# Int8 tiles in the quantised layer of a six-layer network, with its softmax work dealt out anew among the engines

### Which function is being tuned?

```python
def fq(x, s):
    return jnp.clip(ste_round(x / s), -128.0, 127.0) * s

def int_softmax(attn, s):
    x_int = ste_round(attn / s)
    x_int = x_int - jnp.max(x_int, axis=-1, keepdims=True)
    x0_int = jnp.floor(-0.6931 / s)
    x_int = jnp.maximum(x_int, EXP_N * x0_int)          # EXP_N = 30
    q = ste_floor(x_int / x0_int)
    r = x_int - x0_int * q
    z = r + jnp.floor(1.353 / s)
    c_int = jnp.floor(0.344 / (0.3585 * s * s))
    exp_int = ste_floor((z * z + c_int) * jnp.exp2(EXP_N - q))
    exp_sum = jnp.sum(exp_int, axis=-1, keepdims=True)
    factor = ste_floor(2.0 ** 32 / exp_sum)
    out_int = ste_floor(exp_int * factor / 2.0 ** 25)
    return out_int / 2.0 ** 7

x_norm = fq(layernorm(x, g1, beta1), s_n1)
qkv = fq(jnp.einsum('bnc,dc->bnd', x_norm, fq(w_qkv, s_wqkv)) + b_qkv, s_qkv)
...                                                     # 12 heads of 16 channels
attn = int_softmax(fq(jnp.einsum('bhnd,bhmd->bhnm', q, k) * 16 ** -0.5, s_attn), s_attn)
x_attn = jnp.einsum('bhnm,bhmd->bhnd', attn, v)
...
x_attn = fq(jnp.einsum('bnc,dc->bnd', x_attn, fq(w_proj, s_wproj)) + b_proj, s_sv)
x = fq(x + x_attn, s_r1)
x_norm = fq(layernorm(x, g2, beta2), s_n2)
h = fq(gelu(jnp.einsum('bnc,dc->bnd', x_norm, fq(w_fc1, s_wfc1)) + b_fc1), s_act)
h = fq(jnp.einsum('bnd,cd->bnc', h, fq(w_fc2, s_wfc2)) + b_fc2, s_m2)
x = fq(x + h, s_r2)
```

### Which lines change?

Tiles that hold rounded values become int8, and the write to them stands in the place of the two clipping ops and of the added constant; an integer operand is then one copy to bf16. The scores go to three int8 buffers, made two heads ahead. The maximum and the clamp are added up to one offset per row by VectorE, and the differences become two ScalarE ops (Relu with the offset as bias). The weighting moves from ScalarE to GpSimd, the copies of the later batches' heads and the rounding behind the projection of the first three batches from GpSimd to ScalarE, the addition to the stream to VectorE. The factors are made in four ops, spread over two steps, with their intermediate values in PSUM. The preparing of rows and columns for the feed-forward part, one chain at step 22 before, is spread over steps 14 to 27. The constants take some more small ops ahead of the loop.

```diff
-        nh = ctx.sb("q_nh", [CH, 2, T], F16)
+        nh = ctx.sb("q_nh", [CH, 2, T], I8)
...
-        lt = ctx.sb("q_lt", [P, 2, QT, L], F16)
-        nm = ctx.sb("q_nm", [P, 2, QT])
+        LT = 3
+        GROUP = NH // 2
+        lt = ctx.sb("q_lt", [P, LT, QT, L], I8)
+        nm = ctx.sb("q_nm", [P, 4, QT, 2])
+        off = ctx.sb("q_off", [P, 4, QT])
...
+        ratios = ps[:, 7, 0:GROUP * QT]
+        over = ps[:, 7, GROUP * QT:2 * GROUP * QT]
...
             @block.gpsimd
-                def clip(h):
-                    pool.wait_ge(shifted, h + 1)
-                    both = lt[:, h % 2, :, :].rearrange("p q k -> p (q k)")
-                    pool.tensor_scalar(both, both, CENTRE + 127.0, CENTRE - 128.0, ALU.min, ALU.max).then_inc(clipped, 1)
...
+                def weigh(p):
+                    if p % GROUP == 0:
+                        pool.wait_ge(factor, p // GROUP + 1)
+                    if p >= 2:
+                        pool.wait_ge(turned, p - 1)
+                    for q in range(QT):
+                        pool.tensor_scalar(pi[:, p % 2, q, :], ex[:, p % NH, q, :], fac[:, p % NH, q:q + 1], FLOOR,
+                                           ALU.mult, ALU.add).then_inc(prob, 1)
...
+                def exponent(h):
                     pool.wait_ge(quot, h + 1)
                     if h >= 3:
                         pool.wait_ge(expd, (h - 2) * QT)
                     pool.tensor_scalar(e2[:, h % 3, :, :].rearrange("p q k -> p (q k)"), qi[:, h % 2, :], -128.0,
-                                       (127 + EXP_N + CENTRE) * 128.0, ALU.mult, ALU.add).then_inc(expo, 1)
...
+                                       (127 - 2 + CENTRE) * 128.0, ALU.mult, ALU.add).then_inc(expo, 1)
+
+                pool.wait_ge(constants, 1)
+                for h in range(HEADS + LAG):
+                    if h >= LAG:
+                        weigh(h - LAG)
+                    if 1 <= h <= HEADS:
+                        exponent(h - 1)
+                    if h < HEADS:
+                        quotient(h)
...
             @block.vector
-                    integers(nT[:, c, at], nh[:, c, at], nh[:, c, at], n_part, n + 1, n_ready)
+                    v.tensor_copy(nT[:, c, at], nh[:, c, at]).then_inc(n_ready, 1)
...
-                    integers(qk[:, at:at + BANK], qh[:, n % 4, :], qh[:, n % 4, :], q_part, n + 1, qk_ready)
+                    v.tensor_copy(qk[:, at:at + BANK], qh[:, n % 4, :]).then_inc(qk_ready, 1)
...
-                def start(h):
-
-                    v.wait_ge(clipped, h + 1)
-                    v.tensor_reduce(nm[:, h % 2, :], lt[:, h % 2, :, :], AX.X, ALU.max, negate=True).then_inc(negmax, 1)
+                def maximum(h):
+
+                    v.wait_ge(shifted, h + 1)
+                    v.tensor_reduce(nm[:, h % 4, :, 0], lt[:, h % LT, :, :], AX.X, ALU.max, negate=True).then_inc(negmax, 1)
+
+                def from_clamp(h):
+
                     v.wait_ge(negmax, h + 1)
-                    if h >= 2:
-                        v.wait_ge(rest, h - 1)
-                    for q in range(QT):
-                        v.tensor_scalar(xi[:, h % 2, q, :], lt[:, h % 2, q, :], nm[:, h % 2, q:q + 1], k(K_CLAMP), ALU.add,
-                                        ALU.max).then_inc(diff, 1)
+                    if h >= 4:
+                        v.wait_ge(diff, (h - 3) * QT)
+                    v.tensor_reduce(off[:, h % 4, :], nm[:, h % 4, :, :], AX.X, ALU.add).then_inc(offset, 1)
...
                 def factors(j):
 
-                    v.wait_ge(expd, (j + 1) * GROUP * QT)
+                    v.wait_ge(ratio, 3 * j + 3)
                     if j >= 2:
                         v.wait_ge(prob, (j - 1) * GROUP * QT)
...
+                    v.tensor_tensor(group(fac, j), f1[:, :], over, ALU.subtract).then_inc(factor, 1)
...
                 for n in range(STEPS):
-                    if n < HEADS:
-                        start(n)
+                    j, part = divmod(n - 8, GROUP)
+                    fresh = n >= 8 and part == 0 and j < HEADS // GROUP
+                    if n + 1 < HEADS:
+                        maximum(n + 1)
+                    if fresh:
+                        nearest(j)
                     if 0 <= n - LAG - 1 < HEADS:
                         take_turned(n - LAG - 1)
+                    if fresh:
+                        above(j)
                     if 0 <= n - 2 < HEADS:
-                        exponential(n - 2)
+                        exponential(n - 2, 0)
+                    if n + 1 < HEADS:
+                        from_clamp(n + 1)
+                    if fresh:
+                        factors(j)
+                    if 0 <= n - 2 < HEADS:
+                        exponential(n - 2, 1)
                         if (n - 2) % GROUP == GROUP - 1:
-                            factors((n - 2) // GROUP)
+                            reciprocals((n - 2) // GROUP)
...
                 read_projection(3)
-                v.wait_ge(proj_read, 4)
-                v.wait_ge(unit, NT)
-                requantise(3, S_SV, S_R1)
+                to_stream(3)
+                v.wait_ge(in_stream, 4)
+                step(v.tensor_scalar(r8[:, 3, :], pj[:, 3, :], r(S_R1), None, ALU.mult))
+                step(v.tensor_scalar(batch(U, 3), r8[:, 3, :], s(S_R1), None, ALU.mult))
                 statistics(2)
                 normalise(2)
...
             @block.scalar
-                    act.activation(lt[:, h % 2, :, :].rearrange("p q k -> p (q k)"), ps[:, h % 2, :], ACT.Identity,
-                                   scale=kf[:, K_ATTN:K_ATTN + 1], bias=kf[:, K_CENTRE:K_CENTRE + 1]).then_inc(shifted, 1)
...
+                    act.activation(lt[:, h % LT, :, :].rearrange("p q k -> p (q k)"), ps[:, h % 2, :], ACT.Copy,
+                                   scale=kf[:, K_ATTN:K_ATTN + 1]).then_inc(shifted, 1)
+
+                def above_clamp(h):
+                    act.wait_ge(offset, h + 1)
                     if h >= 2:
...
+                        act.wait_ge(rest, h - 1)
                     for q in range(QT):
-                        act.activation(pi[:, p % 2, q, :], ex[:, p % NH, q, :], ACT.Identity, scale=fac[:, p % NH, q:q + 1],
-                                       bias=kf[:, K_FLOOR:K_FLOOR + 1]).then_inc(prob, 1)
+                        act.activation(xi[:, h % 2, q, :], lt[:, h % LT, q, :], ACT.Relu, bias=off[:, h % 4, q:q + 1]).then_inc(diff, 1)
...
+                def requantise(b):
+                    act.wait_ge(in_stream, b + 1)
+                    act.activation(r8[:, b, :], pj[:, b, :], ACT.Copy, scale=rc[:, S_R1:S_R1 + 1]).then_inc(requanted, 1)
+
+                def restore(b):
+                    act.wait_ge(requanted, b + 1)
+                    act.activation(batch(U, b), r8[:, b, :], ACT.Copy, scale=sc[:, S_R1:S_R1 + 1]).then_inc(requant, 1)
...
             @block.tensor
                 score(0)
+                score(1)
                 for n in range(STEPS):
-                    if n + 1 < HEADS:
-                        score(n + 1)
+                    if n + 2 < HEADS:
+                        score(n + 2)
```

More of the change, by code:

```diff
@@ L18 @@
 I16 = mybir.dt.int16
+I8 = mybir.dt.int8
 I32 = mybir.dt.int32
@@ L1177, in quantised_layer @@
         S = lambda n: ctx.sem(f"l3_{n}")
-        loaded, vec, constants, scaled, stats, var, std, normed, turned_n, centred, n_ready, n_part = (
+        loaded, vec, constants, scaled, stats, var, std, normed, turned_n, centred, n_ready = (
             S("loaded"), S("vec"), S("constants"), S("scaled"), S("stats"), S("var"), S("std"), S("normed"), S("turned_n"),
[L1180 to L1185, removed]
+            S("centred"), S("n_ready"))
+        proj, evac, qk_ready, v_proj, v_steps, v_ready = (
+            S("proj"), S("evac"), S("qk_ready"), S("v_proj"), S("v_steps"), S("v_ready"))
+        taken_first, taken, minus, unit = S("taken_first"), S("taken"), S("minus"), S("unit")
+        ratio, prepared, in_stream, requanted = S("ratio"), S("prepared"), S("in_stream"), S("requanted")
+        scores, shifted, negmax, offset, diff, quot, rest, expo, square, expd, factor = (
+            S("scores"), S("shifted"), S("negmax"), S("offset"), S("diff"), S("quot"), S("rest"),
             S("expo"), S("square"), S("expd"), S("factor"))
@@ L1188, in quantised_layer @@
         o_turned, oT_sb, o_proj = S("o_turned"), S("oT_sb"), S("o_proj")
-        proj_read, pool_steps, requant = S("proj_read"), S("pool_steps"), S("requant")
-        up, gelu, h_round, h_clip, hq, down, down_read, added, rounded, scaled2 = (
-            S("up"), S("gelu"), S("h_round"), S("h_clip"), S("hq"), S("down"), S("down_read"), S("added"), S("rounded"), S("scaled2"))
+        proj_read, requant = S("proj_read"), S("requant")
+        up, gelu, h_round, hq, down, down_read, added, rounded, scaled2 = (
+            S("up"), S("gelu"), S("h_round"), S("hq"), S("down"), S("down_read"), S("added"), S("rounded"), S("scaled2"))
```

(127 more changed lines are left out.)

153 lines of the change are left out of this document (47 added, 106 removed).

### Where does the old version spend its time?

The page is one execution under the profiler, slowest core; times in us unless marked ns, Lnnn a source line. Parts: engine busy times, 40 slices in busy tenths (PEclk is TensorE's granted clock), DMA queues, the critical chain, the costliest instruction groups (busy, mean ns, idle before and its releaser), DMA issues. The chain is left out here.

```text
span 1064.3 us, 17931 instructions
## 1 busy us (share of the span) xinstructions
PE 895.1 (84%) x6186; PEld 593.8 (56%) x6186; DVE 809.3 (76%) x1719; ACT 581.4 (55%) x983; POOL 492.1 (46%) x499
## 2 busy tenths in 40 slices
PE   8769999995989977666778758999999978857995
PEld 3323333334559942223335337898889955657995
DVE  6479999997476358999996688678888677484666
ACT  2765455330357635676776444677667337256662
POOL 0006666664026607785872002367777600015773
PEclk8889999998899976555555768999999989879998
DMA  5067666533000046000000046499998178112564
GB/s 136 1 179 184 168 164 170 148 73 88 2 1 2 2 133 137 1 1 1 0 1 2 0 130 176 141 260 265 253 270 245 59 207 216 52 21 67 184 221 158
DMA packets 73018, 120.19 MB, mean 113 GB/s; under 512 B 24704, under 2 KB 47632, under 8 KB 72928
## 3 DMA queue, kind: packets, MB, share of 16 engines
q1 hardware_dynamic: 68080, 108.85, 38.5%
q0 software_dynamic: 4848, 10.20, 2.8%
HBM read 90.83 MB, written 19.40 MB: 104 GB/s over the span
## 5 line engine op out<-in xcount | busy, mean ns | idle before, releaser
L463 POOL TENSOR_TENSOR hC<-hs,Cb 128x1024 f32<-128x1024 f32 x47 | 110.8, 2358 | 126.6 <-DVE hs L502 126.6
L502 DVE TENSOR_TENSOR_SCAN hs<-ps_l,dBu 128x1024 f32<-128x1024 f32 x48 | 109.9, 2290 | 2.8 <-ACT ps_l L594 1.2
L662 PE MATMUL ps_l<-hC,selT 128*96 128x512 f32 x192 | 93.3, 609 | 1.5 <-POOL hC L463 1.5
L594 ACT ACTIVATE ps_l<-d_sp,Am 128x1020 f32<-128x1020 f32 x48 | 53.5, 1115 | 71.5 <-DVE hs L502 71.3
L647 PE MATMUL ps_l<-du,sel 96*128 96x512 f32 x192 | 90.5, 593 | 1.4 <-DVE dBu L495 1.4
L2175 POOL DMA_INDIRECT scratch_y<-m_o,m_xg x42 | 69.1, 1644 | 9.6 <-issue 9.6
L786 POOL TENSOR_TENSOR n_Pl<-n_PT,n_Ph 128x352 f16<-128x352 f32 x48 | 40.8, 854 | 66.1 <-ACT n_Ph L914 48.7
L2238 DVE TENSOR_TENSOR m_h_lo<-m_h,m_h_hi 128x512 f16<-128x512 f32 x62 | 42.8, 691 | 35.4 <-POOL m_h_hi L2152 32.3
L1771 PE MATMUL ps_l<-q_xi,identh 128*128 128x512 f16 x48 | 28.6, 596 | 48.5 <-POOL q_qi L1265 25.2
L2568 PE MATMUL ps_m<-m_wd_hi,m_h_hi 128*128 128x192 f16 x248 | 62.6, 252 | 5.8 <-DVE m_h_lo L2238 3.6
L2152 POOL CAST m_h_hi<-m_h 128x512 f16<-128x512 f32 x50 | 40.8, 815 | 55.1 <-DVE m_h L2227 55.0
(11 more groups left out here) (595 smaller groups left out, 3008.5 us busy)
## 6 DMA issues: line engine op xcount, KB each, us to landing
d_sp<-scan_d SPq DMA_DIRECT2D x48, 512.0 KB, 4.6
m_sta<-in_m_ua SPq DMA_DIRECT2D x25, 512.0 KB, 4.4
m_stb<-in_m_ub SPq DMA_DIRECT2D x50, 256.0 KB, 5.7
m_std<-in_m_dn SPq DMA_DIRECT2D x25, 384.0 KB, 6.8
gw_dn_in<-gw_dn SPq DMA_DIRECT2D x10, 576.0 KB
scratch_x<-zero SPq DMA_DIRECT2D x1, 4416.0 KB, 16.5
m_xg<-scratch_x SPq DMA_DIRECT2D x21, 193.0 KB, 5.9
gw_dn_in<-in_g_dn SPq DMA_DIRECT2D x5, 576.0 KB, 9.9
```

The lines of the kernel that those rows point to most:

```text
L463: pool.tensor_tensor(hC[:, n % 2, :], hs[:, n % 2, :], Cb[:, which(n), :], ALU.mult).then_inc(weighted, 1)
L502: v.tensor_tensor_scan(hs[:, n % 2, ::step], dA(n)[:, ::step], dBu[:, n % 2, ::step], 0.0, ALU.mult, ALU.add).then_inc(scanned, 1)
L594: act.activation(dst[:, :, o:o + L - 1], d_sp[:, n % NSP, :].rearrange("p (b t) -> p b t", t=L)[:, :, o:o + L - 1], ACT.Exp, scale=Am[:, c ...
L662: mm = pe.matmul(ps[0:DI, 6 + half, :], selT[:, n % NG, :], hC[:, n % 2, half * BANK:(half + 1) * BANK], start=(n == STEPS), stop=(m == ST ...
```

### How fast was the old version?

| | |
|---|---|
| time, median of three (lowest, highest) | 1062.25 us (1059.97, 1064.69) |
| the profiled execution's own time | 1066.19 us |
| span of the profile | 1064.3 us |
| TensorE busy | 895.1 us, 84% |
| VectorE busy | 809.3 us, 76% |
| ScalarE busy | 581.4 us, 55% |
| GpSimd busy | 492.1 us, 46% |

### Did it help?

Faster: a run takes 3.8% less time than it did.

The changed kernel takes 1023.64 us (median of four, 1018.47 to 1026.50) beside 1063.47 us for the kernel before on the same chip: a ratio of 0.9621, 95% interval 0.9580 to 0.9662. The span of the profile goes from 1064.3 to 1024.7 us.

The account below looks back on a forecast made before the run. VectorE was taken as the bound before, GpSimd after, at 2.75 us a head. Savings of 20 us in the loop, 3 ahead, 3 and 5 behind made 31 off 1062: 1031 us, 1016 to 1046 in 8 of 10 cases.

Parts of the forecast that it names:

- the differences: Loop of 48 heads: moving two differences of 0.486 us and most chained factor steps off VectorE saves 20 us.
- VectorE's head: Loop: VectorE's work per head falls from about 3.2 us to some 2.2 us.
- the new pace: Loop: GpSimd becomes the bound at 2.75 us a head, 2.46 of ops and some 0.3 of gaps.
- The weighting: Loop, on GpSimd: two weighting ops per head, estimated at 0.53 us each.
- ScalarE's head: Loop: ScalarE stays near 2.45 us a head, about 2.6 with the copies of heads.
- Ahead of the loop: Before the heads: operands need one VectorE op instead of two, saving 3 us.
- The chain behind the third projection: Behind the loop: seven GpSimd ops become three on VectorE and ScalarE, about 3 us less.
- The fewer ops behind the loop: Last batch's chain, two norm clips, rounding after gelu and closing adds lose ops, together about 5 us.

### Why was the prediction right in size and wrong in its reason?

**The outcome.** 40 us went by a sum of parts, 27.6 of them in the loop of heads (20 were forecast) and 11.8 behind it (8 were forecast). No single part made most of it. That the total came out near the forecast is luck in this sense: parts that were not counted made up for one that brought nothing.

Of the loop's 27.6 us, putting parts back into the changed kernel showed 7 to 8 us for the small chains of VectorE that are now spread (5.0 of them in one step, 7.56 us long with the preparing chain and 2.59 without), 4 us for the clip of the scores that left GpSimd, and 5 to 7 us for scaling the scores two heads ahead into three buffers. The clip's 4 us were measured with the weightings on ScalarE and hold for that split. With all of these put back together, and the differences on VectorE and the weightings on ScalarE again, the loop took 144.3 us and the kernel 1044.2 us. TensorE's clock has no part in the loop's gain: 0.50 and 0.52 were granted there before (434 to 480 and 480 to 562 us) and 0.50 after (434 to 520), close to its lower level of 1.2 GHz.

The last 10.5 us of the loop are known only by subtraction: what was still changed there are the copies of heads and the rounding behind each projection, which left GpSimd, the place of each projection, which comes two steps later, and the operands of the first steps. By the steps they lie in the first twelve (35.8 us with the parts put back, 39.8 before) and the last twenty-three (67.8 and 73.3), where these ops stand; none was run alone. The trace before shows one place where the ops that left GpSimd held the loop up. The differences of a head are there at 514.54 us, but GpSimd first makes two copies for heads, three ops of the rounding and a clip, and TensorE waits 2.72 us for the quotient in a step of 4.92 us:

```profile
512.91 0.74 POOL L1250 COPY q_qkb<-q_qk 128x256 bf16<-128x256 bf16 x2
513.60 0.94 DVE L1443 TENSOR_SCALAR q_xi<-q_lt,q_nm,q_kf 128x256 f16<-128x256 f16 x2
513.64 0.58 POOL L1238 TENSOR_SCALAR q_pj<-q_pj,q_rc 128x384 f32<-128x384 f32 x1
...
516.40 0.77 POOL L1265 TENSOR_SCALAR q_qi<-q_xi,q_kf 128x512 f16<-128x512 f16 x1
517.23 0.61 PE L1771 MATMUL ps_l<-q_xi,identh 128*128 128x512 f16 x1 [2.72 <-POOL q_qi L1265]
```

What lies behind the loop is told below.

**Step that failed: the differences.** The prediction took the mean distance of two heads, 3.29 us, for VectorE's plain work on a head (3.2 us), and drew 20 us from moving the two differences to ScalarE. With the differences back on VectorE and the weightings back on ScalarE, all else as changed, the kernel took 1025.26 us beside 1023.64, and the loop 126.1 us beside 127.2: the move is worth nothing that these runs can tell from zero. With the small chains put back as well, the loop took 134.5 us with the move and 134.2 without. What it would bring to the kernel before, with nothing else changed, was not run. The mean had been made by long steps. Before the change 31 of 47 steps averaged 2.76 us, and 16 took 3.6 to 7.95. With the other parts of the change in place VectorE's head fell to 83.36 / 86 x 2.68 = 2.60 us with the differences still on it.

**Step that held: the new pace.** GpSimd was forecast as the bound at 2.75 us a head, 2.46 of them busy. It is busy for 77.19 / 86 x 2.71 = 2.43, and a head takes 2.71 on average; this mean is again made by a few longer steps, as most plain ones take 2.59. The weighting was priced at 0.53 us and took 0.49. One more op of 0.352 us on GpSimd lengthened the plain steps from 2.59 to 2.91 us, so GpSimd does set their pace, but it is a pace that VectorE also keeps with the differences on it (2.68).

**Terms that were mis-sized.** ScalarE's head was put at 2.6 us and takes 69.85 / 86 x 2.71 = 2.20. VectorE's was put at 2.2 and takes 64.99 / 86 x 2.71 = 2.05. Ahead of the loop 3 us were counted and 0.9 came. The chain behind the third projection was counted at 3 us, and is that much shorter: seven GpSimd ops from 573.67 to 578.53 us before, three ops from 546.89 to 548.79 us now. But that projection is now read 12.5 us after the last remainder instead of 10.4, so most of it is given back; in the changed kernel the sums of a batch are turned and projected two steps later (TURN is LAG + NH + 5 instead of + 3):

```profile
546.89 0.61 DVE L1381 SCALAR_TENSOR_TENSOR q_pj<-q_p,q_sc,q_U 128x384 f32<-128x384 int8 x1
...
548.18 0.61 ACT L1642 ACTIVATE q_U<-q_r,q_sc 128x384 f32<-128x384 int8 x1
```

**What was not foreseen: TensorE's clock behind the loop.** The fewer ops behind the loop (the last batch's chain, the second norm, the gelu's rounding and the closing adds) were counted at 5 us. The stretch from the first gelu to the start of the last addition shrank from 31.2 us (591.8 to 623.0) to 19.6 (561.1 to 580.7), nearly all of what was won behind the loop. Windows and TensorE's timeline, first before, then after (the ten matmuls of L70 and L71 are filler whose result nobody reads):

```profile
593.69 2.32 PE L70 MATMUL ps_l<-q_wqk 96*128 96x512 bf16 x10
598.82 3.60 PE L1854 MATMUL ps_l<-q_nT,q_w 96*128 96x512 bf16 x8 [2.81 <-DVE q_nT L1409]
...
595.00:598.00 3.00, 1.01 (x5) 0.28 (x3) 2.74 (x9) 2.19 (x4) 0.00 (x0) 1.00 0.00 0
598.00:600.00 2.00, 1.18 (x3) 0.44 (x4) 1.97 (x6) 0.10 (x1) 0.00 (x0) 0.61 0.00 0
603.00:610.00 7.00, 6.92 (x32) 3.77 (x31) 2.55 (x9) 1.05 (x3) 0.00 (x0) 0.50 0.00 0
...
604.39 1.14 PE L1870 MATMUL ps_l<-q_w,q_hi 128*128 128x192 bf16 x6
```

```profile
562.99 2.32 PE L71 MATMUL ps_l<-q_wqk 96*128 96x512 bf16 x10
566.79 1.90 PE L1871 MATMUL ps_l<-q_nT,q_w 96*128 96x512 bf16 x8 [1.49 <-DVE q_nT L1375]
...
565.00:568.00 3.00, 1.51 (x8) 0.60 (x7) 3.00 (x10) 2.05 (x4) 0.00 (x0) 1.00 0.00 0
571.00:575.00 4.00, 3.13 (x22) 1.64 (x21) 1.96 (x6) 2.46 (x4) 0.00 (x0) 1.00 0.00 0
...
569.39 0.67 PE L1887 MATMUL ps_l<-q_w,q_hi 128*128 128x192 bf16 x6
```

Before, TensorE waits 2.81 us for the two-op clip of the norm on VectorE, and then the granted clock falls from 1.00 (2.4 GHz) to 0.50 (1.2 GHz) for the rest of the feed-forward part: six matmuls take 1.14 us instead of 0.67, and in the window 603 to 610 us TensorE is busy 6.92 of 7 us. After, the norm's one copy ends the wait at 1.49 us and the clock stays at 1.00. From TensorE's restart to the end of the last addition 24.7 us (598.82 to 623.54) become 14.6 (566.79 to 581.35). In the nine edited kernels, which all keep the new feed-forward part, the stretch behind the loop takes 48.5 to 50.6 us, TensorE waits 1.48 to 1.49 us at this place, and the clock behind it is 0.98 to 1.00.

Of the 10 us, 7.9 lie between TensorE's restart and the end of its last matmul (598.82 to 618.47 us before, 566.79 to 578.55 after), the other 2.3 in the adds behind. In the first of these TensorE was busy for 18.38 of 19.65 us before, VectorE for 13.93; after, the same 73 matmuls took 10.36 of 11.76 us and VectorE 8.84. So TensorE at its lower clock was the fullest engine there. As an estimate from these rows, the higher clock alone could have taken up to 19.65 - 13.93 = 5.7 us, the fewer VectorE ops alone up to 19.65 - 18.38 = 1.3, and the rest needed both; no run separated the two. That the shorter wait kept the clock up fits these rows too, but an earlier wait also shrank, from 1.59 us to 0.41, and the two-op clip was not put back alone, so it is not shown.

**The factors over PSUM.** Before, the comparison in the factor chain, its fourth op, took 0.62 us while GpSimd's quotient ran, and 0.17 us in the last group, when GpSimd stood still; after, the same comparison takes 0.165 to 0.175 us in all eight groups:

```profile
511.48 0.77 POOL L1265 TENSOR_SCALAR q_qi<-q_xi,q_kf 128x512 f16<-128x512 f16 x1
511.64 0.62 DVE L1474 TENSOR_TENSOR q_f<-q_f 128x12 f32<-128x12 f32 x1
...
566.13 0.17 DVE L1474 TENSOR_TENSOR q_f<-q_f 128x12 f32<-128x12 f32 x1
```

```profile
L1452 DVE TENSOR_TENSOR ps_l<-q_f,ps_l x8: 165/166/175, 424.8 to 536.1; 128x12 f32<-128x12 f32 x8
```

The Trainium skill, page "SBUF — State Buffer", section "Who interferes with whom", says that a VectorE instruction with two SBUF inputs contends with a GpSimd instruction that reads SBUF, and that the second to start waits out the first; by that rule the op with one input in PSUM is free of it. The trace agrees: 0.62 us beside a GpSimd op, 0.17 without, and the 0.62 us end as the quotient ends (512.25). What the move to PSUM brought by itself was not run.

**Moving work off a full engine.** The move of the differences to ScalarE and of the weightings to GpSimd came out even. GpSimd filled up instead of VectorE: it is 90% busy with the weightings and 56% (47.89 of 86 us) without, and the op added to it showed that it then sets the pace. The Trainium skill, page "Perfetto Trace Analysis", section "Optimizing Scalar/DVE Operations", says that with VectorE saturated it may make sense to offload work to ScalarE or even GpSimd. VectorE was saturated here, before the change (44.69 of 46 us) and with the move undone (83.36 of 86), and the move still brought no time that the runs show: 1023.64 us with it and 1025.26 without.

### What carries over to other kernels?

List the steps of a loop one by one before taking a busy share or a mean for its pace: a mean of 3.29 us was here made of 31 steps that averaged 2.76 and of 16 of 3.6 to 7.95. Spreading the small ops that filled many of the long ones was worth 7 to 8 us, moving plain work off the fullest engine nothing. Put a change's parts back one at a time even when the forecast came true; here the part that carried the forecast was worth nothing. Look at the granted clock of the stages behind a chain that you shorten: here a wait of TensorE of 1.49 us instead of 2.81 came with a clock of 1.00 instead of 0.50 for what followed.

### What did the runs show that I had not expected?

A write to int8 cost no more here than one to f16: VectorE's 128x384 op from PSUM took 0.609 us to int8 after the change and 0.612 to f16 before (medians). On ScalarE the scaling of the scores took 0.681 us to int8 and 0.778 to f16, but the latter also adds a bias. GpSimd's 128x192 f32 op with constants took 0.352 us, the same shape with per-partition operands 0.495. A chain of 17 small ops on VectorE, of 0.06 to 0.66 us each, stopped the other three engines for over 5 us once, and nearly the same ops spread over 14 steps leave no step longer than 3.2 us where they stand.
